# Attention stage of a hybrid block: key and query halves by even and odd tiles, values in every step, one maximum and one row operation for two heads, four query slots, and straight-line code in place of loops

**Profile.** The page is one execution under the profiler, slowest core; times in us unless marked ns, Lnnn a source line. Parts: engine busy times, 40 slices in busy tenths (PEclk is TensorE's granted clock), DMA queues, the critical chain, the costliest instruction groups (busy, mean ns, idle before and its releaser), DMA issues. The chain is left out here.

```text
span 7630.6 us, 144443 instructions
## 1 busy us (share of the span) xinstructions
PE 6240.2 (82%) x46464; PEld 2837.3 (37%) x46464; DVE 4889.8 (64%) x8075; ACT 3929.7 (51%) x5618; POOL 4524.7 (59%) x4754
## 2 busy tenths in 40 slices
PE   5787787688888888888888888888888888888566
PEld 3444444333333333333333333333333333333344
DVE  6888888655555555555555555555555555555999
ACT  4555555355555555555555555555555555555333
POOL 3444444366666666666666666666666666665677
PEclk9999999788898988898888888898989888899788
DMA  1222222365565555556555555555555555554322
GB/s 48 83 67 76 76 67 84 97 177 172 167 172 170 168 169 170 172 169 173 170 167 170 172 162 173 166 171 169 168 171 171 170 169 171 168 171 135 99 94 77
DMA packets 835400, 1099.20 MB, mean 144 GB/s; under 512 B 69936, under 2 KB 780660, under 8 KB 834932
## 3 DMA queue, kind: packets, MB, share of 16 engines
q1 hardware_dynamic: 834932, 1091.77, 48.7%
HBM read 568.20 MB, written 523.23 MB: 143 GB/s over the span
## 5 line engine op out<-in xcount | busy, mean ns | idle before, releaser
L1068 DVE TENSOR_REDUCE at_mx_sb<-at_mx 128x1 f32<-128x512 f32 x4096 | 2629.0, 685 | 1921.1 <-PE at_mx L1148 1309.4
L999 ACT ACTIVATE at_p<-at_st 128x1024 f32<-128x1024 f32 x2048 | 2096.6, 1024 | 1456.0 <-PE at_st L1112 1447.3
L976 POOL TENSOR_TENSOR at_pos<-at_win,at_one 128x384 f16<-128x384 f32 x2048 | 1694.4, 827 | 1874.3 <-DMA at_win<-scr_tab 1874.3
L978 POOL TENSOR_TENSOR at_pos<-at_win,at_pos 128x384 f16<-128x384 f32 x2048 | 1871.1, 914 | 160.7
L1134 PE MATMUL at_mx<-at_k,at_q 55*128 55x512 f16 (+3 forms) x5376 | 1404.4, 354 | 385.6 <-DVE at_mx_sb L1068 263.5
L994 ACT ACTIVATE at_tab<-at_tab_bank 128x384 f32<-128x384 f32 x2048 | 1006.7, 492 | 1126.1 <-PE at_tab_bank L1159 1070.2
L1182 PE MATMUL at_o<-at_p,at_v 128*32 128x512 f32 x8192 | 1285.5, 716 | 0.3 <-ACT at_p L999 0.3
L1159 PE MATMUL at_tab_bank<-at_wt,at_q 51*128 51x384 f16 x2048 | 713.5, 348 | 331.4 <-DVE at_q L1044 232.8
L1100 PE MATMUL at_st<-at_q,at_k 55*128 55x512 f16 (+3 forms) x5376 | 891.0, 353 | 81.3 <-issue 81.3
L1112 PE MATMUL at_st<-at_ident_h,at_pos 128*128 128x128 f16 x11264 | 938.2, 234 | 0.0
L1112 PEld LDWEIGHTS at_st<-at_ident_h,at_pos 128*128 128x128 f16 x11264 | 782.8, 105 | 228.8 <-issue 120.5
(11 more groups left out here) (179 smaller groups left out, 6355.1 us busy)
## 6 DMA issues: line engine op xcount, KB each, us to landing
scr_tab<-at_tab SPq DMA_DIRECT2D x1024, 384.0 KB, 4.3
at_win<-scr_tab SPq DMA_DIRECT2D x1024, 384.0 KB, 3.7
at_k<-scr_k SPq DMA_DIRECT2D x768, 64.0 KB, 2.6
scr_v<-pj_vp SPq DMA_DIRECT2D x32, 1024.0 KB, 5.3
at_v<-scr_v SPq DMA_DIRECT2D x128, 256.0 KB, 2.7
pj_xl<-in_x SPq DMA_DIRECT2D x32, 512.0 KB, 6.0
scr_x<-pj_xb SPq DMA_DIRECT2D x32, 512.0 KB, 3.1
at_q<-scr_q SPq DMA_DIRECT2D x256, 64.0 KB
```

Of the source, the lines that this page charges most:

```text
L976: pool.tensor_tensor(part[:, 0:TW], src[:], one[:].to_broadcast([P, TW]), ALU.mult).then_inc(tab_hi, 1)
L978: pool.tensor_tensor(part[:, LO:WW], src[:], part[:, 0:TW], ALU.subtract).then_inc(tab_lo, 1)
L999: act.activation(pt[s % PTS][:], st[s % 2][:], ACT.Exp).then_inc(exp_done, 1)
L1068: dve.tensor_reduce(mx[i // NT][:, kh, col:col + 1], mx_bank[hh][:], AX_X, ALU.max, negate=True)\
```

**Timings so far.**

| what | value |
|---|---|
| time, median of 3 runs (lowest to highest) | 7624.15 us (7617.22 to 7633.53) |
| the profiled execution: time, span | 7632.41 us, 7630.6 us |
| mean granted TensorE clock in it | 0.883 of full speed |
| PE busy | 6240.2 us (82%) |
| DVE busy | 4889.8 us (64%) |
| POOL busy | 4524.7 us (59%) |
| ACT busy | 3929.7 us (51%) |
| stretch 1420 to 6640 us (inside `attend`): PE busy, granted clock | 4430.73 us of 5220, 0.88 |

**Task.**

```python
# h = 16 heads, hd = 16, w = 128; x after layernorm, b = 16, s = 1024
content = jnp.einsum('bhik,bhjk->bhij', q, k) / scale
idx = jnp.arange(s)
offsets = jnp.clip(idx[None, :] - idx[:, None], -w, w) + w
rp = jnp.einsum('bhik,rk->bhir', q, Wr) + br
pos = jnp.take_along_axis(rp, jnp.broadcast_to(offsets, (b, h, s, s)), axis=-1)
attn = jax.nn.softmax(content + pos, axis=-1)
out = jnp.einsum('bhij,bhjk->bhik', attn, v)
```

**Change tried.** In `attend` a half is now the even or the odd 128-tiles, not the first or the second four, so that every step has one or two position tiles for each head. The maxima of both heads lie in one two-bank tile and are reduced by one DVE operation a step. The maxima are spread into a matrix that is zero elsewhere, so that four multiplies give rows for both heads, and one DVE operation on 128 partitions adds them. The turn comes ahead of the step's maxima and the table multiply of steps 6 and 14 at the step's end. Values are multiplied in 256-query blocks in nearly every step. Queries have four slots. The hardware loops of all three stages are written out.

```diff
+NQ = 4
-            for u in range(4):
-                body(u, u // 2, u % 2, (True, u > 0, u > 1), nu - 1 - u)
-            if nb > 3:
-                with eng.Fori(2, nb - 1) as b:
...
+            for u in range(nu + 2):
+                body(u, u // 2, u % 2, (u < nu, 0 < u <= nu, u > 1), nu - 1 - u)
...
+def alternate(x, n):
+    return [y for y in range(n, NTI, 2) if abs(y - x) <= 1]
...
-        mx_bank = [m.ps(f"at_mx{i}", [P, CH]) for i in range(2)]
+        mx_bank = m.ps("at_mx", [P, HP * CH])
-        qs = [m.sb(f"at_q{i}", [P, S], F16) for i in range(NSL)]
+        qs = [m.sb(f"at_q{i}", [P, S], F16) for i in range(NQ)]
-        mneg = [m.sb(f"at_mneg{i}", [P, HP * NT], F16) for i in range(2)]
+        mneg = [m.sb(f"at_mneg{i}", [P, NT, P], F16) for i in range(2)]
...
-                with eng.Fori(1, LOOPS) as it:
-                    for j in range(NSL):
-                        body(it * NSL + j, j, lambda k, j=j: it + (j + k) // NSL, {d: True for d in (-1, 0, 1, 2)})
+        def values_at(s):
+            if s < 2:
+                return [(-1, STEPS - 2 + s)]
+            if s < 5:
+                return []
+            return [(0, x) for x in range(2 * (s - 5), 2 * (s - 5) + 2)] if s < 8 else [(0, s - 2)]
+        def turns(body):
+            for n in range(-2, npairs + 1):
+                body(n, lambda d, n=n: 0 <= n + d < npairs)
... (DVE)
-                for hh in range(HP):
-                    r = hh * HB + ROW_MAX
-                    row = qs[slot][r:r + 1, h * CH:(h + 1) * CH]
-                    dve.tensor_tensor(row, tab_bank[r:r + 1, :], row, ALU.add).then_inc(mrow_set, 1)
+                row = qs[n % NQ][:, h * CH:(h + 1) * CH]
+                dve.tensor_tensor(row, tab_bank[:], row, ALU.add).then_inc(mrow_set, 1)
...
-                        for hh in range(HP):
-                            col = hh * NT + i % NT
-                            dve.wait_ge(mx_ready[hh], p * STEPS + w + 1)
-                            dve.tensor_reduce(mx[i // NT][:, kh, col:col + 1], mx_bank[hh][:], AX_X, ALU.max, negate=True)\
-                               .then_inc(mx_done, 1)
+                        dve.wait_ge(mx_ready, p * STEPS + w + 1)
+                        dve.tensor_reduce(mx[i // NT][:, kh, i % NT::NT], mx_bank[:].rearrange("p (hh c) -> p hh c", hh=HP),
+                                          AX_X, ALU.max, negate=True).then_inc(mx_done, 1)
... (PE: the same products by even and odd tiles, through a strided view)
+                        pe.matmul(st[s % 2][:, hh * CH + ta * P:hh * CH + tb * P].rearrange("p (t c) -> p t c", c=P),
+                                  k[r0:r0 + ROWS, v, jt * P:(jt + 1) * P], tiles(q, r0)[:, half, ta:tb, :],
+                                  start=(at == 0), stop=True, skip_group_check=True)
...
-                            wait_pos(pe, mx_done, n * 2 * STEPS + 2 * w + hh - 1)
+                wait_pos(pe, mx_done, n * STEPS + w)
... (values of step x: jt, half = x // 2, x % 2)
-                        mm = pe.matmul(o_bank[r0:r0 + VW, :], vs[slot][:, jt, hh * VW:(hh + 1) * VW],
-                                       pt[(2 * jt + half) % PTS][:, hh * CH:(hh + 1) * CH], start=(jt == 0),
+                        mm = pe.matmul(o_bank[r0:r0 + VW, half * 2 * P:(half + 1) * 2 * P], vs[n % NSL][:, jt, hh * VW:(hh + 1) * VW],
+                                       pt[x % PTS][:, hh * CH + q2 * 2 * P:hh * CH + (q2 + 1) * 2 * P], start=(x == 0),
... (PE, order in a step)
+                    if on(0):
+                        scores_main(n, s)
+                    if s not in TURNS and on(2):
+                        table(n + 2, s)
+                    if turn:
+                        turn_maxima(n + 1, TURNS.index(s), min(n + 2, npairs) * STEPS + (s if on(2) else 0))
+                    if on(p - n):
+                        maxima_main(p, w)
+                        maxima_near(p, w)
+                    if on(0):
+                        scores_near(n, s)
...
+                    for d, x in values_at(s):
+                        if on(d):
+                            values(n + d, x)
+                    if s in TURNS and on(2):
+                        if turn:
+                            pe.wait_ge(mrow_set, (n + 1) * 2 + TURNS.index(s) + 1)
+                        table(n + 2, s)
```

More of the change, by code:

```diff
@@ L49 @@
 NSL = 3
-TLAG = 4
+NQ = 4
 MLEAD = 2
+HALF = S // 2
 PTS = 8
@@ L816, in attend @@
         (blank, one_set, c_loaded, zeros_written, rows_set, ident_set, wt_split, wt_loaded, tab_ready, tab_taken,
[L817 removed]
+         tab_hi, tab_lo, mx_ready, mx_done, mneg_done, mrow_ready, mrow_set, st_ready, exp_done, av_done, o_copied,
          out_ready, rden_done, att_done, att_stored) = m.sems(
              "blank one_set c_loaded zeros_written rows_set ident_set wt_split wt_loaded tab_ready tab_taken "
[L820 removed]
+             "tab_hi tab_lo mx_ready mx_done mneg_done mrow_ready mrow_set st_ready exp_done av_done o_copied "
              "out_ready rden_done att_done att_stored")
[L822 to L823 removed]
+        q_loaded = m.sems(" ".join(f"q_loaded{i}" for i in range(NQ)))
+        k_loaded, v_loaded = [m.sems(" ".join(f"{n}_loaded{i}" for i in range(NSL))) for n in "kv"]
         tab_written, win_loaded = [m.sems(" ".join(f"{n}{c}" for c in range(TGS))) for n in ("tab_written", "win_loaded")]
[L826 to L828 removed]
         TURNS = (STEPS // 2 - MLEAD, STEPS - MLEAD)
@@ L926, in store_att, with body @@
                              att[:].rearrange("p t w -> p (t w)")).then_inc(att_stored, 16)
-            def body(n, j, gen, on):
+            def body(n, on):
+                if n == -2:
+                    load_q(0, 0)
+                    load_q(1, 1)
                 for s in range(STEPS):
[L930 to L939, removed]
+                    if s == 0 and n > -2 and on(3):
+                        wait_pos(sp, st_ready, n * STEPS)
+                        load_q(n + 3, (n + 3) % NQ)
+                    if s == 3 and on(2):
+                        wait_pos(sp, st_ready, n * STEPS)
+                        load_k(n + 2, (n + 2) % NSL)
+                        wait_pos(sp, av_done, n * STEPS)
+                        load_v(n + 2, (n + 2) % NSL)
+                    if s == 6 and on(-1):
                         store_att(n - 1)
                     if s % HP == 1:
[L942 to L953, removed]
+                        c = (s - 3) // HP
+                        if c >= 0 and on(2):
+                            read_windows(n + 2, c)
+                        if c < 0 and on(1):
+                            read_windows(n + 1, NTI - 1)
+                        if on(2):
+                            write_tables(n + 2, s // HP)
+            turns(body)
             sp.wait_ge(att_stored, 16 * npairs)
@@ L960, in _, with split @@
             pool.memset(wt[:], 0.0).then_inc(blank, 1)
+            for h in range(2):
+                pool.memset(mneg[h][:], 0.0).then_inc(blank, 1)
             pool.memset(one[:], 1.0).then_inc(one_set, 1)
             pool.wait_ge(one_set, 1)
[L964 to L969, removed]
+            def split(p):
+                wait_pos(pool, st_ready, (p - 2) * STEPS)
+                for u in range(STEPS):
                     c, hh = u // HP, u % HP
-                    part, src = pos[(j + d) % NSL][:, c, hh, :], win[c][:, hh, :]
-                    if u == 0:
-                        wait_pos(pool, st_ready, (p - 2) * STEPS)
+                    part, src = pos[p % NSL][:, c, hh, :], win[c][:, hh, :]
                     if hh == 0:
@@ L978, in body @@
                     pool.tensor_tensor(part[:, LO:WW], src[:], part[:, 0:TW], ALU.subtract).then_inc(tab_lo, 1)
-            turns(pool, body)
+            for p in range(npairs):
+                split(p)
         @block.scalar
@@ L997, in exp, with body @@
                 act.wait_ge(st_ready, n * STEPS + s + 1)
-                wait_pos(act, av_done, n * NTI + s // HP + 1 - PTS // HP)
+                wait_pos(act, av_done, n * STEPS + s + 1 - PTS)
                 act.activation(pt[s % PTS][:], st[s % 2][:], ACT.Exp).then_inc(exp_done, 1)
-            def body(n, j, gen, on):
+            def body(n, on):
                 for s in range(STEPS):
-                    if s == 2 and on[-1]:
+                    if s == 2 and on(-1):
                         copy_o(n - 1)
-                    if on[2 if s >= TLAG else 1]:
-                        take_table(*table_of(n, s))
-                    if on[0]:
+                    if s not in TURNS and on(2):
+                        take_table(n + 2, s)
+                    if on(0):
                         exp(n, s)
-            turns(act, body)
+                    if s in TURNS and on(2):
+                        take_table(n + 2, s)
+            turns(body)
         @block.vector
@@ L1015, in _ @@
             dve.memset(zeros[:], 0.0).then_inc(blank, 1)
-            for s in range(NSL):
```

(194 more changed lines are left out.)

40 lines of the change are left out of this document (10 added, 30 removed).

**After the run.** Faster: a run takes 2.9% less time than it did.

The changed kernel takes 7401.55 us (median of 4; 7387.42 to 7404.48) beside 7622.48 us for the kernel before (median of 4 runs). The ratio is 0.9705, 95% interval 0.9688 to 0.9721: about 221 us less, a third of the forecast gain. In the profiled execution, of 7401.86 us, the span was 7399.8 us and the mean granted clock 0.904.

What follows compares the result with a forecast made beforehand. PE was taken to bound the attention stage. Savings of 250 + 220 + 330 + 120 + 40 less 320 gave 640 us, near 6980; shorter small waits on ACT made it 6930 us, range 6740 to 7180.

Steps and rivals of the forecast that it cites:

- The step that failed: Attention stage: PE bounds it, busy about 85%, no other engine reaching 65%, so PE's idle time, clock and instruction count decide.
- The pass boundaries: Attention stage's hardware loop: each boundary costs about 6 us, 41 times; straight-line code should save 250 us.
- The waits for the row operations and the maxima: PE in the attention stage: row-operation waits of 215.2 us all go, about 220; maxima waits of 240.2 us halve, saving 120.
- The clock: PE around each turn: granted clock of 0.83 partly recovers, counted at 1.3 us a half-pair, 330 us for 256.
- The price of 32 more short multiplies and of values in half widths: PE in the attention stage: added multiplies cost 2.5 us a pair in all, 320 us.
- the fixed part of a value multiply: PE's value multiplies: estimated at 0.1 to 0.15 us of 1.07 us, costing 1 us a pair at half width.
- The loops of the other stages: Stages other than attention: writing out their hardware loops may give 40 us.
- The way to end slower: PE in attention: clock doesn't recover, half-width values cost as much as whole ones; about 8020 us; chance of slower 0.05.

**Why the prediction was wrong.**

The direction was right and the size was not: 6930 us was forecast, with 7180 us as the upper end, and 7401.55 us was measured.

**The main cause.** The attention stage has a floor that the change left alone: on the one DMA queue a window read (position terms coming back from DRAM) waits for the landing of the table (the same terms on their way there) that was written two steps before, and the next table write stands behind that read. Four such rounds make a half-pair (half of a pair of heads, with one turn of the maxima); at 5.15 us a round on average that is the 20.61 us which the changed kernel took. Issuing the write ahead of the read, with nothing else altered, took the changed kernel from 7401.55 to 6620.82 us and the half-pair from 20.61 to 17.63 us. Without that exchange what PE had gained inside a pass came back as one new wait, 718 us for ACT, which itself waited 1312 us for the queue's writes.

**The step that failed** is the first: that PE bounds the stage because no other engine reaches 65% busy, so that PE's idle time, clock and instruction count decide. PE did hold the kernel before: with its loops written out and the write put first it still took 20.47 us a half-pair. But a second limit lay at the same pace right beneath, and busy shares don't show it, since it is a serial chain of issue, landing, issue. It could have been read before: the queue's own waits in the kernel before give 2711 us for the read behind the landing from 1500 to 6600 us, more than half of the stretch. A write lands 4.3 us after its issue at the median, and the next write follows the waiting read by 0.5 to 0.6 us, so by this estimate a round is at least 4.8 us and four are 19.3 us, before the queue's other loads. The half-pair inside a pass, on which the forecast itself rested, was 20.15 us. The sum took 330 + 220 + 120 us, or 2.6 us a half-pair, off something that was already within some 5% of that floor.

**The pass boundaries** of the hardware loops, forecast at 250 us: right. With the loops of all three stages written out and nothing else, the old kernel took 7373.1 us, 257 us less, or 6.3 us for each of 41 boundaries. This is the whole of the measured gain; the changed kernel, which has straight code and all the other parts of the change, is 28 us slower than that one. What makes up the 28 us wasn't isolated; eight buffers for tables on their way to DRAM, in place of four, brought the changed kernel to 7356.75 us.

**The waits for the row operations and the maxima**, forecast at 220 and 120 us: they did go (215.2 to nothing, 240.2 to 7.1 us), but the time didn't, since PE waits for the tables in their place. With the write issued ahead of the read PE's waits in the stage are 137 us for the maxima, 74 us ahead of the turn and 110 us for ACT.

**The clock**, forecast at 330 us: in the stage 0.89 before and 0.93 after, with PE still idle at each late table; 1.00 once the write went first and PE was busy for 92%. The gain came in part and was waited away: PE's busy time in the stage fell from 4693.56 to 4470.62 us, while its idle time stayed where it was, 786 us before and 779 us after.

**The price of 32 more short multiplies and of values in half widths**, forecast at 320 us: too high, as far as it can be told. PE's busy time in the stage, multiplied by the clock, is 4693.56 x 0.89 = 4177 us before (1550 to 7030 us) and 4146.87 x 1.00 = 4147 us for the changed kernel with the write first (1550 to 6040 us). This is an estimate from overlapped records and a rounded clock, with whatever the change saved on PE elsewhere set against the price, but it leaves no room for 320 us net. No run shows by itself the 0.1 to 0.15 us that the forecast took as the fixed part of a value multiply. The kernel with the write first, at 1009 us below the one before, gains more than the forecast sum of 640 us: between these stretches PE's busy time fell by 547 us, where clock and price together were to give 330 - 320 = 10 us, and its idle time by 443 us.

**The loops of the other stages**, forecast at 40 us: nothing. In the profiled executions the first turn comes at 1525.8 us before and at 1548.7 us after, so the way to it became no shorter, and the time from the last turn to the end is 594 and 596 us.

**The way to end slower**, half-width values as dear as whole ones and a clock that doesn't recover: eight half-width value multiplies take 0.64 us where eight whole ones took 1.07 us, and the stage's clock rose, so it didn't come about.

**What to carry to other kernels.**

Before pricing what an engine will save, read what the DMA queues wait for, and add up the longest round of issue, landing and next issue in the stage: a queue that waits for its own earlier write sets a pace that no engine's busy share shows. In a queue that is served in order, put what is ready ahead of what has to wait. When two limits lie at nearly the same pace, lifting either alone shows almost nothing (with the loops written out, 28 us less for the queue's order alone and 28 us more for the rest of the change alone), and both together show all of it (752 us from 7373.1 to 6620.8 us).

**What the runs showed of the hardware.**

- A boundary of a hardware loop over the stage's three-pair body cost 6.3 us on average (257 us over 41, with the loops of the other stages in it; by the stage alone, from the first turn to the last, 280 us or 6.8 us). The profile shows 95.2 + 81.3 = 176.5 us of "issue" waits of PE at two lines of the stage, 4.3 us a boundary. The lower clock around the boundary may be the rest; that wasn't isolated.
- The same table write landed sooner when it was issued ahead of the window read and not behind it: 3.5 us instead of 4.5 us at the median, and the reads took 4.0 to 4.1 us instead of 3.7 us. This is no matter of traffic: the old order on PE with the loops written out moved 178 to 179 GB/s either way, with the same two medians for the writes.
- At this pass boundary of the kernel before, the granted clock fell ahead of the boundary's waits and not in them. PE there, and a stretch behind it:

```profile
4002.49 1.07 PE L1182 MATMUL at_o<-at_p,at_v 128*32 128x512 f32 x8
...
4006.52 0.33 PE L1159 MATMUL at_tab_bank<-at_wt,at_q 51*128 51x384 f16 x1 [1.19 <-DVE at_q L1044]
...
4008.71 1.92 PE L1182 MATMUL at_o<-at_p,at_v 128*32 128x512 f32 x8
4012.27 0.61 PE L1100 MATMUL at_st<-at_q,at_k 55*128 55x512 f16 x2 [1.64 <-issue]
...
4015.91 0.58 PE L1134 MATMUL at_mx<-at_k,at_q 55*128 55x384 f16 x3 [2.40 <-issue]
```

```profile
4010.00:4020.00 10.00, 5.96 (x30) 2.04 (x30) 2.19 (x4) 2.27 (x4) 6.59 (x9) 0.50 0.50 143
```

  The same eight value multiplies take 1.07 us and then 1.92 us: the clock had fallen to its 1.2 GHz level after PE had waited 1.19 us for DVE, and PE stayed there through the boundary's "issue" waits (0.50 from 4010 to 4020 us).
- The granted clock was 0.93 in the stage with 718 us of waits for ACT, and 1.00 (the 2.4 GHz level) from 2000 us on with 110 us of them. The busy share alone doesn't order the runs: the old order on PE with the loops written out was busy for 88% at 0.91, the changed kernel for 85% at 0.93. Which waits count wasn't isolated.
